# A recommendation tower on one core: which sample blocks look up their tenth table on TensorE, and where two tables' high parts lie for VectorE

**Profiler page.** One profiled execution on the slowest core, in us unless ns is written; L12 is line 12 of the kernel. 1 busy time (PEld: TensorE's weight loads), 2 busy tenths in 40 slices (PEclk: granted clock), 3 DMA queues, 4 the chain that ended last, 5 costly groups with the idle time before them and its releaser, 6 DMA issues.

```text
span 363.4 us, 14159 instructions
## 1 busy us (share of the span) xinstructions
PE 322.5 (89%) x6236; PEld 305.6 (84%) x6236; DVE 261.7 (72%) x500; ACT 111.0 (31%) x219; POOL 255.9 (70%) x275
## 2 busy tenths in 40 slices
PE   0465876999999999999799997999999999999996
PEld 0454866999889978998689987999889998899985
DVE  3999868699749976698837976399467987492221
ACT  3658321123303322132312333122231323023331
POOL 5777777777777777777777777777777777777300
PEclk9999889999999999999999999999999999999999
DMA  5966843334332343133232442224331333311100
GB/s 208 314 224 200 269 117 88 83 92 111 80 87 84 92 107 88 56 104 102 70 93 58 103 116 70 74 80 112 90 87 52 113 95 77 87 57 51 36 0 3
DMA packets 20381, 36.63 MB, mean 101 GB/s; under 512 B 6253, under 2 KB 9197, under 8 KB 20364
## 3 DMA queue, kind: packets, MB, share of 16 engines
q1 hardware_dynamic: 11788, 18.85, 17.9%
q0 software_dynamic: 8576, 17.58, 17.6%
HBM read 36.40 MB, written 0.01 MB: 100 GB/s over the span
## 4 chain that ended last, share of the span: by engine, by line
POOL 39%; PE 37%; issue 13%; DVE 7%; DMA 2%; ACT 1%; POOLq 0%; SPq 0%; DVEq 0%
POOL rows L328 37%; PE lk L353 8%; PE lk L355 8%; PE mx L423 6%; PE gm L400 6%; DVE onehot L594 4%; PE mx L433 4%; PE tp L388 3%; POOL last_rows L307 2%; DVE table_lo L579 2%; PE mx L418 2%; DMA idb<-in_id_columns_dram 1%; DMA rows<-in_tbl_dram,ids_sb 1%; ACT eT L500 1%; ACT featsT L507 0%
## 5 line engine op out<-in xcount | busy, mean ns | idle before, releaser
L328 POOL DMA_INDIRECT rows<-in_tbl_dram,ids_sb x256 | 243.8, 952 | 79.5 <-issue 77.4
L594 DVE TENSOR_SCALAR onehot<-idb,row_of 128x513 fp32r<-128x513 int32 x312 | 205.9, 741 | 24.6 <-PE lk L355 18.5
L353 PE MATMUL lk<-onehot,table_hi 128*128 128x256 f32 x592 | 148.7, 291 | 21.8 <-DVE table_lo L579 21.8
L355 PE MATMUL lk<-onehot,table_lo 128*128 128x256 f32 x592 | 144.6, 284 | 0.0
L353 PEld LDWEIGHTS lk<-onehot,table_hi 128*128 128x128 f32 x592 | 113.8, 192 | 22.6 <-issue 22.4
L355 PEld LDWEIGHTS lk<-onehot,table_lo 128*128 128x128 f32 x592 | 113.7, 192 | 0.2
L489 ACT ACTIVATE eT<-lk 128x512 f32<-128x512 f32 x40 | 26.7, 668 | 142.5 <-PE lk L355 137.0
L599 DVE STREAM_TRANSPOSE gram_i<-gm 128x864 f32<-128x864 f32 x16 | 17.3, 1083 | 63.3 <-PE gm L400 63.3
L400 PE MATMUL gm<-eT 128*27 128x27 f32 x4096 | 52.8, 194 | 10.6 <-issue 4.3
L400 PEld LDWEIGHTS gm<-eT 128*27 128x27 f32 x4096 | 44.0, 104 | 19.8 <-issue 16.9
L423 PE MATMUL mx<-featsT,weights 117*128 117x128 f32 x384 | 54.2, 277 | 0.7 <-ACT featsT L507 0.2
(11 more groups left out here) (34 smaller groups left out, 100.4 us busy)
## 6 DMA issues: line engine op xcount, KB each, us to landing
idb<-in_id_columns_dram SPq DMA_DIRECT2D x39, 258.0 KB
weights<-in_tbl_dram SPq DMA_DIRECT2D x10, 512.0 KB, 5.2
rows<-in_tbl_dram,ids_sb POOLq DMA_INDIRECT x256, 2.5
dT<-in_r_dense_features_dram SPq DMA_DIRECT2D x16, 64.0 KB
weights<-in_W_top_dram SPq DMA_DIRECT2D x1, 702.0 KB
weights<-in_W_top_dram SPq DMA_DIRECT2D x1, 512.0 KB, 5.4
h1T<-in_W_top_dram SPq DMA_DIRECT2D x1, 256.0 KB, 8.9
weights<-in_W_top_dram SPq DMA_DIRECT2D x1, 256.0 KB, 3.4
```

The costliest lines, as they stand in the source:

```text
L328: pool.indirect_dma_start(rows[t % T][:, x - NM, :], None, tables[f], bass.IndirectOffsetOnAxis(ids_sb[:, t, f:f + 1], 0)).then_inc(rows_i ...
L353: pe.matmul(lk[q % 2][:, h, :], table_hi[:, j, c, :], onehot[q % HOT][:, c, BS * h:BS * h + BS], start=(c == 0), stop=False)
L355: last_mm = pe.matmul(lk[q % 2][:, h, :], table_lo[:, j, c, :], onehot[q % HOT][:, c, BS * h:BS * h + BS], start=False, stop=(c == VC - 1))
L594: dve.tensor_scalar(onehot[q % HOT][:, c, 0:IDP * IDW], idb[n % 2][:, :, 0:IDW], row_of[:, c:c + 1], None, ALU.is_equal).then_inc(onehot_o ...
```

**Old kernel.**

| what | value |
|---|---|
| time, median of 3 runs | 365.65 us (365.32 to 367.21) |
| the profiled execution's own time, its span | 365.62 us, 363.4 us |
| TensorE (PE) busy | 322.5 us, 89% |
| TensorE's weight loads (PEld) | 305.6 us, 84% |
| VectorE (DVE) busy | 261.7 us, 72% |
| GpSimd (POOL) busy; idle before its 256 quad gathers | 255.9 us, 70%; 79.5 us, of it 77.4 "issue" |
| quad gather, issue to landing, median | 2.5 us |
| granted TensorE clock, mean | 0.991 |

**Computes.**

```python
e = jnp.stack([tbl_f[ids[:, f]] for f in range(26)], axis=1)      # (2048, 26, 128)
sd = jnp.einsum('bfd,bd->bf', e, dense)
ss = jnp.einsum('bfd,bgd->bfg', e, e)
z = jnp.concatenate([dense, sd, ss[:, iu, ju]], axis=1)           # iu, ju: upper triangle, k=1
h = jnp.concatenate([z, dense], axis=1)
h = jnp.maximum(h @ W_top1 + b_top1, 0.0)
h = jnp.maximum(h @ W_top2 + b_top2, 0.0)
y = h @ W_top3
```

**Change tried.** The tenth table is gathered in blocks 1, 3, 5 and 7 instead of 1 to 4, and looked up in blocks 2, 4 and 6 instead of 5 to 7. GpSimd's wait ahead of such gathers asks for the last pair of block s - 2 instead of s - 1 (block 1: of block 0, as before). ScalarE writes the high parts of tables 8 and 9 to PSUM too, both to the bank of `mx_banks`, and VectorE subtracts those.

```diff
--- before.py
+++ after.py
@@ -72,13 +72,14 @@
 
 
     NM0 = 8
-    TEN = 5
     PAIRS, PAIRS0 = NM // 2, NM0 // 2
     RAW = 3
 
     HOT = 3
 
     RAW_AT = (0, 1, 2, 0, 1, 2, 0, 1, 2, 0)
+
+    LOW_AT = (0, 1, 0, 1, 0, 1, 0, 1, 1, 1)
     RAW_COUNT = [RAW_AT[:j + 1].count(RAW_AT[j]) for j in range(NM)]
     order = slot_order(F)
     assert PAIRS == 5 and PAIRS0 == 4 and ITEMS == 27
@@ -299,7 +300,7 @@
 
                 if s > 0:
 
-                    pool.wait_ge(looked_up, PAIRS * s)
+                    pool.wait_ge(looked_up, PAIRS * max(s - 2, 0) + PAIRS)
                     pool.sem_inc(pool_steps, 1)
                 for h in range(0 if s == 0 else 1, 2):
                     for i in range(T):
@@ -314,7 +315,7 @@
                     pool.wait_ge(ids_first_in if t == 0 else ids_in, 16)
                     pool.sem_inc(pool_steps, 1)
                 for k in range(FILLS):
-                    if t % T == 0 and k == FILLS - 1 and t < T * TEN:
+                    if t % T == 0 and k == FILLS - 1 and (t == 0 or t // T % 2 == 1):
                         if t == 0:
                             pool.wait_ge(ids_in, 16)
                             pool.sem_inc(pool_steps, 1)
@@ -366,19 +367,21 @@
 
                 q = PAIRS - 1
                 pe.wait_ge(looked_copied, PAIRS * s + q)
+                with pe.If(s < 1):
+                    pe.wait_ge(extra_in, 16 * 2 * T)
+                    turn_extra(q, 0)
+                    turn_extra(q, 1).then_inc(looked_up, 1)
                 with pe.If(s > 0):
                     pe.wait_ge(onehot_ok[q % HOT], VC * len(range(q % HOT, PAIRS, HOT)) * s + VC * (q // HOT + 1))
                     pe.wait_ge(hi_ok, NM)
                     pe.wait_ge(lo_ok, NM)
                     look_up(q, 0)
-                with pe.If(s < 1):
-                    pe.wait_ge(extra_in, 16 * 2 * T)
-                    turn_extra(q, 0)
-                with pe.If(s > TEN - 1):
-                    look_up(q, 1).then_inc(looked_up, 1)
-                with pe.If(s < TEN):
-                    pe.wait_ge(extra_in, 16 * T * s + 16 * 2 * T)
-                    turn_extra(q, 1).then_inc(looked_up, 1)
+                    with pe.If(s % 2 > 0):
+
+                        pe.wait_ge(extra_in, 16 * s + 16 * (2 * T + 1))
+                        turn_extra(q, 1).then_inc(looked_up, 1)
+                    with pe.If(s % 2 < 1):
+                        look_up(q, 1).then_inc(looked_up, 1)
 
             def turn(s, i, k):
 
@@ -473,11 +476,10 @@
         def _(act):
             def table_high(j):
                 act.wait_ge(raw_in[RAW_AT[j]], 16 * RAW_COUNT[j])
-                if j < NM0:
-                    if j >= 2:
-
-                        act.wait_ge(lo_ok, j - 1)
-                    act.activation(hi_for_low[j % 2].bitcast(fp32r), raw_table(j), ACT.Copy).then_inc(hi_for_low_ok, 1)
+                if j >= 2:
+
+                    act.wait_ge(lo_ok, j - 1 if j < NM0 else j)
+                act.activation(hi_for_low[LOW_AT[j]].bitcast(fp32r), raw_table(j), ACT.Copy).then_inc(hi_for_low_ok, 1)
                 act.activation(table_hi[:, j, :, :].rearrange("p c d -> p (c d)"), raw_table(j),
                                ACT.Copy).then_inc(hi_ok, 1)
 
@@ -570,13 +572,8 @@
         @block.vector
         def _(dve):
             def table_low(j):
-                if j < NM0:
-                    dve.wait_ge(hi_for_low_ok, j + 1)
-                    high = hi_for_low[j % 2]
-                else:
-                    dve.wait_ge(hi_ok, j + 1)
-                    high = table_hi[:, j, :, :].rearrange("p c d -> p (c d)").bitcast(fp32)
-                dve.tensor_tensor(table_lo[:, j, :, :].rearrange("p c d -> p (c d)"), raw_table(j), high,
+                dve.wait_ge(hi_for_low_ok, j + 1)
+                dve.tensor_tensor(table_lo[:, j, :, :].rearrange("p c d -> p (c d)"), raw_table(j), hi_for_low[LOW_AT[j]],
                                   ALU.subtract).then_inc(lo_ok, 1)
 
             def compare_ids(s, q):
```

**Outcome.** The edit saved 1.0% of the run time.

| what | before | after |
|---|---|---|
| time, median | 365.6 us | 362.21 us (361.14 to 362.87, 4 runs) |
| ratio of after to before, 95% interval | | 0.9898 [0.9872, 0.9923] |
| the profiled execution's own time, its span | 365.62 us, 363.4 us | 362.42 us, 360.1 us |
| second Gram of block 0 done, by VectorE's transpose of it | 64.17 us | 64.45 us |
| from there to the second Gram of block 7 | 287.93 us | 284.35 us |

Beside later runs the change took 362.54 us, with a ratio of 0.9909 [0.9893, 0.9926].

What follows compares the result with a forecast made beforehand. GpSimd's gathers and TensorE bound blocks 1 to 7 in turn; the 4.4 us of waits go, but the last quad's landing limits the gain: 365.65 - 2.5 = 363.2 us, 8 times in 10 between 362.3 and 365.2 us.

Steps and rivals of the forecast that it cites:

- Which bound holds in each block: Blocks 1 to 7: GpSimd and TensorE take turns as bound; four nine-blocks in a row bring two waits, 4.4 us.
- the two paces: Blocks 1 to 7: GpSimd 42.3 us with nine look-ups, 39.8 us with ten; TensorE 40.2 and 41.3 us.
- GpSimd still ends at about 339.8 us, the last quad lands near 342.7, so TensorE waits for it and the end moves by 2.5 us: Block 7's end: unchanged gather count keeps GpSimd's end, so TensorE's turn moves only from 345.24 to 342.7 us.
- TensorE would be there by about 340 us: Last quad of block 7: without the two waits and with nine look-ups there, TensorE would reach it by about 340 us.
- the failed cap: Block 7's end: the last quad's landing near 342.7 us limits the gain to 2.5 us of the 4.4 us of waits.
- The copies at the start: nothing: Start: two more ScalarE operations of about 1 us fall in gaps, VectorE subtracts at the same pace; no change in time.
- The other side: Block 0: both copies, 2 us, delay its last look-ups and later quads hold up GpSimd; about 367 us. Slower by over 0.5%: 0.05.

**Why the prediction was right in direction and too small.**

**Main cause.** TensorE no longer waits for gathered rows. Before, four blocks in a row (1 to 4) looked up nine tables and gathered the tenth. Such a block costs GpSimd 34 gathers at 1.24 us, 42.3 us, and TensorE only 40.2 us, so the gathers' lead shrank by some 2 us a block, and TensorE waited 2.67 us in block 3 and 1.75 us in block 4. With those blocks apart the waits are gone. The new order alone, without the PSUM copies, took 363.76 us (ratio 0.9935), 2.4 us of the gain by the ratio; the copies alone 364.24 us (0.9962), 1.4 us; both together 362.21 us (0.9898), 3.7 us by the ratio and 3.4 us by the medians. In the profiles the time from block 0's second Gram to block 7's fell by 3.58 us: the 4.42 us of waits, less 0.85 us that the 14 Grams in between took longer.

**Which bound holds in each block: right.** The forecast took the waits from the two paces. The strongest test of it was the mirror image, ten look-ups in blocks 1 to 3 and nine in 4 to 7: no wait for rows, 362.72 us (0.9913). A row of four nine-table blocks is harmless when the lead was built up ahead of it.

**"GpSimd still ends at about 339.8 us, the last quad lands near 342.7, so TensorE waits for it and the end moves by 2.5 us": this step failed.** GpSimd didn't set the end. TensorE turned the last quad at 341.94 us with no wait. With two more gathers put ahead of block 1 the last gather ended 2.65 us later than in the change run beside it (340.74 against 338.09 us) and was still not waited for, and the time was 362.62 against 362.54 us. With the order alone the last gather ended at 340.09 us, even later than forecast, and TensorE turned its quad at 342.43 us without a wait.

The landing was put too late. 342.7 us is 2.9 us after the end of the last gather, but the profile of before has a quad gather's 2.5 us to landing from its start: in block 4 the gather started at 218.95 us, its rows were in at 221.38 us, and TensorE turned them at 221.52 us. From 338.90 us on that gives 341.5 us (an estimate), not 342.7 us. The gain was therefore not capped at 2.5 us; the profile's turn of the last quad moved by 3.30 us.

**"TensorE would be there by about 340 us": wrong too, by 2 us the other way.** 345.24 less the 4.4 us of waits is 340.8 us; a further gain from nine look-ups in block 7 was counted twice, since another block gets a tenth in exchange. The rest is the Grams: block 7's first now runs while GpSimd still gathers and takes 3.81 us instead of 2.34 us, while the thirteen others of blocks 1 to 7 take 0.62 us less together. With block 0 ending 0.28 us later that is 340.8 + 1.5 - 0.6 + 0.3 = 342.0 us, against 341.94 us measured. Of two wrong terms the failed cap was the one that the forecast used. That the forecast came within 1.0 us of the measured time is partly luck: its cap wasn't there, and the 1.47 us of the slower Gram, which it didn't count, took back part of what the cap had left out.

**"The copies at the start: nothing": wrong.** No cost of the two more ScalarE operations shows: with the copies alone block 0 ended at 64.46 us, before at 64.17 us, and in the two profiles of the change at 64.45 and 63.66 us. But the profile of before showed two gathers of 1.94 and 1.53 us among hundreds of 0.94 us, just where VectorE subtracted with both inputs in SBUF, and the forecast didn't read them as the target. With the high part in PSUM they take 0.94 us. The Trainium skill has this contention on its page "GPSIMD Engine Reference", section "8. Key points": GpSimd shares its SBUF interfaces with VectorE and contends with VectorE instructions that have two SBUF inputs. The trace agrees for the two subtracts of 1.2 us (1.0 and 0.6 us lost). A third such instruction, an add of 0.69 us, left a gather at its usual 0.94 us: it began 0.14 us after the gather did. What counts in the traces is what VectorE does when the gather starts.

In the old order the way of that gain is shown: all gathers 1.4 us earlier, waits for rows 2.6 us instead of 4.4. In the new order it isn't. One plain gather more in block 0 of the change took 363.89 us (0.9936), as much as the stretched ones did with the order alone, but its profile has no wait for rows, while two more ahead of block 1 cost at most 0.6 us. In that profile 1.01 of the 1.04 us by which it is longer than the change's second one, from block 0 on, lie in the Grams of blocks 1 to 7. What makes the Grams longer, and whether that is how a late GpSimd costs time there, stays open.

**The other side** (two more ScalarE operations hold up block 0, 367 us) didn't happen.

**What to carry to other kernels.**

Where two engines with different paces feed each other through a buffer, add up the lead block by block: the same work in another order costs nothing as long as the lead never runs out, and a run of blocks that eat lead belongs behind blocks that build it. Before a forecast caps a gain with an engine's last instruction, look how late a consumer has been seen to take it without a wait, and count the landing of a transfer from the same point as the profile does. An instruction of an unusual length among hundreds of equal ones is worth a look at what the other engines did in that microsecond.

**What the runs showed of the hardware that was not expected.**

- A gather's issue on GpSimd takes 0.94 us, but 1.94 to 2.04 and 1.53 to 1.60 us beside a VectorE subtract of 128x1024 with both inputs in SBUF; with one of them in PSUM it takes 0.94 us, and the subtract itself 1.2 us either way.
- The start decides. Leaving out the first gather of each run, 14 gathers of the eight profiles took more than 1.05 us. At the start of each a VectorE operation with two SBUF inputs was running or began within 0.03 us, and each gather ended 0.81 to 0.82 us after that operation did. Besides the subtracts these are an addition of 128x512 (0.69 us; the gather took 1.16 us) and products of 128x256 (0.42 us; 1.06 to 1.20 us). Where such an operation began 0.04 us or more into a gather, the gather took 0.97 us at most, but for one of 1.02 us. In two cases the two began within 0.01 us of each other, and the gather kept its 0.94 us.
- A Gram (256 matmul records of 27 columns) took 3.50 to 4.14 us in blocks 1 to 6 of all eight profiles, where the gathers never stop, and 2.34 us once they have ended (the second Gram of block 7 in all eight). The first Gram of block 7 took 2.34 us where the gathers ended 0.3 us after its start (before, and with the copies alone), and 3.2 to 3.8 us where they went on through most of it (the six other profiles). VectorE isn't what slows it: after the change it sat idle through the whole 3.81 us. Whether it is the gathers themselves was not tried.
- TensorE's granted clock fell in block 0, where TensorE has pauses, at other places in each profile. The lowest stretches of 4 us between 24 and 72 us: 0.70 from 36 to 40 us and 0.67 from 52 to 56 us before; 0.51 from 28 to 32 us and 0.50 from 48 to 52 us after; 0.67 from 28 to 32 us and 0.64 from 64 to 68 us in the change's second profile, where layer 2's 8 matmuls took 3.48 us instead of 1.99 us.
